# A gated state-space layer and a mixture of experts on eight cores: projections, bounds and a check moved to other places in the queues

## The chip, the cores and the metric

The kernel runs on the eight NeuronCores of one Trainium2 chip, as one program with the same instructions on every core. Each core computes 256 of the 2048 tokens. The time is that of a whole execution on the device, which is the time of the slowest core, in microseconds; the kernel before was run three times, the median is 78.19 us (77.33 to 78.21). The profile shows one execution in detail, on its slowest core (core 2) and, where asked, on the others.

## What is computed

A layer with adaptive norm has two halves. `mod = silu(c) @ wmod` gives six vectors sa, ca, ga, sb, cb, gb; the gates ga and gb are pushed away from zero to a magnitude of 0.25 at least.

```python
h = layernorm(x) * (1 + ca) + sa
x = x + ga * mamba(h)
h = layernorm(x) * (1 + cb) + sb
x = x + gb * ffn(h)
# mamba: xs, res = split(h @ in_proj.T); u = silu(causal_conv4(xs) + conv_b)
#   dt, B, C = split(u @ x_proj.T); delta = softplus(dt @ dt_proj.T + dt_b)
#   state = exp(delta * A) * state + delta * B * u     (16 states, over the tokens)
#   y = (sum_n state * C + u * D) * silu(res); return y @ out_proj.T
# ffn: 16 experts, 4 chosen by groups and scores, plus a shared one of double width
```

The model width is 128, the inner width 256, and each expert is 128 to 128 to 128. x has the shape 1 x 2048 x 128 and all is float32.

## The kernel before

Each core loads 512 tokens, its own 256 (NEAR, columns 256 to 511) and the 256 before them (FAR). Channels lie on the 128 partitions and tokens in the free dimension; the inner width is two tiles. The fast path counts on strong decay of the states: for each token it takes the first state by a scan over both parts, the second one token back and the others only directly. Beside it the core computes an upper bound of what is left out (`bound_inputs`, `bound_u`, `bound_state` on VectorE, `bound_products` on TensorE), and sums over delta (`check_sums`); `check_decays` makes a number of them, a last product of TensorE adds it over the partitions, and `raise_flag` writes a flag. Every engine reads the flag in `general_path` (L292 to L298); where it is not zero, it runs the general scan over all states. With these inputs it is zero and the general path is skipped by a branch.

The order of the work is written out by hand, one queue per engine, with semaphores between them. The stages are:

- Front (`own_front`, TensorE L454, VectorE L1078, ScalarE `own_run` L719): center x, square, variance, Ln, Exp, normalize and modulate for both parts; tile 0 of the projection is taken by `project` and convolved by VectorE with four taps (`convolve`), tile 1 is projected by four weights already multiplied by the taps (`w_conv1`, L1092, made from `spread_taps`) in `project_conv`; `project_gate` gives z; `front_rows` gives dt, B and C; `project_delta` the input of softplus. `zeros` are products with a zero operand that write to an otherwise unused bank.
- Softplus and scan (`own_scan`): ScalarE does Abs, Exp, a copy and Ln, VectorE adds the pieces (`softplus_lost`, `softplus_base`, `softplus_sum`) into delta; then du, the three terms `y_direct`, `y_one` and the scanned `h_far`, `h_near`. The terms of y are added up in a bank of PSUM by products with the identity (L494 to L498). `setup_res` multiplies the output projection by the gate (w_res), which ScalarE copies out.
- Second norm (`tail`): x and the projected yg and yg_near are centered in one bank, ScalarE squares it (L792), and so on to h, which is split in a high and a low part for three products at reduced format per weight. The weights are split too: ScalarE writes the high parts (`high_weights`, L650), GpSimd the low parts of w_gate in six pieces (L871), VectorE those of w_up in two (L982).
- Experts: nine pairs of units; for each pair TensorE does gate and up (`gate_up`), VectorE multiplies (`expert`, L1255), TensorE does the down product three pairs later (`project_down`). ScalarE weighs the first five pairs (L785) and GpSimd adds them (L887, L893), VectorE weighs and adds the last three (L1276). Between them VectorE does the routing and scales w_down by gb (`scale_down`, L989).

Gate and up of pair q wait until VectorE has multiplied pair q - 2, which sets the banks free. SyncE issues the big loads in the order x FAR, center, x NEAR, setup, projs, w_dt, lates, w_gate, w_up, w_down, and at the end the store; it then waits for the store and after that reads the flag (L312 to L314, L294, L295).

## Time and profile before

| | |
|---|---|
| median of three runs | 78.19 us (77.33 to 78.21) |
| profiled execution | 78.11 us |
| span of its slowest core (core 2) | 76.6 us |
| spans of the eight cores | 73.7 to 76.6 us |
| busy on core 2 | TensorE 61.9 us (81%), VectorE 50.0 (65%), ScalarE 37.7 (49%), GpSimd 15.4 (20%) |
| chain that ended last | VectorE 29%, TensorE 29%, issue 20%, ScalarE 7%, DMA 4% |

The profiled execution took 78.11 us against the 76.6 us from the first to the last instruction of its slowest core. Busy shares are means over stages that have different limits, so the tables by stage, and the order in time, say more than the shares. All products of TensorE go through one helper, L340, and are told apart by their tiles. The granted clock of TensorE is given as a share of its full speed, where 0.50 is the lower of its two levels. Core 2 shows a mean of 0.905, the others 0.926 to 0.953.

### The profile page before, as it was taken

To read this page: it belongs to the slowest core of one execution; us is meant where nothing else is said; L and a number is where in the kernel's file an instruction comes from. 1 tells how busy PE (TensorE), PEld (TensorE's weight loads), DVE (VectorE), ACT (ScalarE), POOL (GpSimd) and SP (SyncE) were. 2 spreads that over 40 slices of the span, in tenths; PEclk is the share of its full clock that TensorE was granted. 3 is DMA by queue.
4 is the path that set the end of the run, shared out by engine and by line. 5 is a ranking of instruction groups with operands and counts; after the bars stand their busy time and mean duration, and the time that the engine had idled before them with its cause. 6 is when DMAs were issued, how large, how long until landed. Compare 5 with 4: busy or idle time off the path is not lost.

```text
span 76.6 us, 1366 instructions; the slowest of 8 cores (73.7 to 76.6 us)
## 1 busy us (share of the span) xinstructions
PE 61.9 (81%) x360; PEld 49.3 (64%) x360; DVE 50.0 (65%) x135; ACT 37.7 (49%) x82; POOL 15.4 (20%) x21
## 2 busy tenths in 40 slices
PE   2989889999999359459998899986999989994000
PEld 2655347889677355015984899975999979982000
DVE  0020668871859899996570079879799989889400
ACT  0624494448979995996001408533187783500000
POOL 3000000000000006979200000014004848520000
PEclk9999999999999975895556999999999999999855
DMA  0959999999800000000000000000000000000030
GB/s 0 192 93 218 288 324 313 298 332 327 311 10 4 0 0 0 0 0 0 0 0 0 0 0 0 0 0 9 4 0 0 0 0 9 0 0 0 3 87 0
DMA packets 2012, 5.40 MB, mean 71 GB/s; under 512 B 337, under 2 KB 1361, under 8 KB 1618
## 3 DMA queue, kind: packets, MB, share of 16 engines
q1 hardware_dynamic: 1712, 5.15, 23.2%
q10 hardware_dynamic: 290, 0.13, 0.7%
q8 instruction: 4, 0.07, 0.4%
q14 instruction: 6, 0.05, 0.3%
HBM read 5.16 MB, written 0.13 MB: 69 GB/s over the span
## 4 chain that ended last, share of the span: by engine, by line
DVE 29%; PE 29%; issue 20%; ACT 7%; DMA 4%; DVEq 2%; SPq 1%; ACTq 0%
PE bank L340 29%; DMA center<-center_in 4%; DVE pair_sum L1276 2%; DVE w_down L989 2%; DVE work L1255 2%; DVE delta L1070 2%; DVE v_base L1056 2%; DVE v_base L1063 2%; ACT work L785 1%; ACT normed L675 1%; ACT routed L785 1%; DVE decayed L1010 1%; DVE bound L1000 1%; DVE rt L1229 1%; DVE pair L1228 1%
## 5 line engine op out<-in xcount | busy, mean ns | idle before, releaser
L871 POOL TENSOR_TENSOR w_gate_lo<-w_gate,w_gate_hi 128x384 fp32r<-128x384 f32 x6 | 7.2, 1224 | 28.3 <-ACT w_gate_hi L650 28.3
L340 PE MATMUL bank<-w_down,work 128*128 128x128 f32 x72 | 9.3, 277 | 0.0
L340 PEld LDWEIGHTS bank<-w_down,work 128*128 128x128 f32 x72 | 8.6, 191 | 0.4 <-issue 0.4
L804 ACT ACTIVATE work<-bank 128x512 f32<-128x512 f32 x9 | 5.5, 609 | 5.2 <-PE bank L340 5.0
L340 PE MATMUL bank<-warm 128*128 128x256 bf16 x42 | 6.8, 316 | 1.3 <-DVE warm L912 1.3
L340 PEld LDWEIGHTS bank<-warm 128*128 128x128 bf16 x42 | 4.5, 115 | 3.6 <-issue 2.4
L1255 DVE TENSOR_TENSOR work<-work,bank 128x512 f32<-128x512 f32 x9 | 6.1, 684 | 0.4 <-DVE bound L1014 0.3
L785 ACT ACTIVATE work<-bank,rt 128x128 f32<-128x128 f32 x16 | 4.6, 376 | 2.4 <-PE bank L340 2.4
L887 POOL TENSOR_TENSOR routed<-routed,work 128x512 f32<-128x512 f32 x3 | 4.3, 1442 | 7.3 <-ACT work L785 7.3
L340 PE MATMUL bank<-h_hi,w_up_hi 128*128 128x256 f32 x18 | 3.8, 295 | 1.3 <-DVE work L1255 1.2
L340 PE MATMUL bank<-h_hi,w_gate_hi 128*128 128x256 f32 x18 | 4.1, 309 | 0.0
L989 DVE TENSOR_TENSOR w_down<-w_down,gb_row 128x768 f32<-128x768 f32 (+2 forms) x4 | 4.0, 1029 | 0.0
L878 POOL TENSOR_TENSOR pair<-rt 128x512 f32<-128x512 f32 x1 | 1.0, 1046 | 14.5 <-DVE rt L1224 14.5
L340 PEld LDWEIGHTS bank<-h_hi,w_up_hi 128*128 128x128 f32 x18 | 2.8, 190 | 1.8 <-issue 1.8
L641 ACT ACT_TABLE_LOAD x2 | 2.6, 1283 | 2.6 <-issue 2.6
L340 PE MATMUL bank<-h,w_conv 128*128 128x253 f32 (+1 forms) x16 | 3.7, 382 | 0.0
L340 PE MATMUL bank<-h_hi,w_gate_lo 128*128 128x256 f32 x18 | 3.6, 282 | 0.0
L340 PE MATMUL bank<-h_hi,w_up_lo 128*128 128x256 f32 x18 | 3.6, 282 | 0.0
L340 PE MATMUL bank<-h_lo,w_gate_hi 128*128 128x256 f32 x18 | 3.6, 282 | 0.0
L340 PE MATMUL bank<-h_lo,w_up_hi 128*128 128x256 f32 x18 | 3.6, 282 | 0.0
L792 ACT ACTIVATE normed<-bank 128x256 f32<-128x256 f32 x1 | 0.4, 385 | 6.3 <-PE bank L340 6.3
L340 PEld LDWEIGHTS bank<-h,w_conv 128*128 128x128 f32 x16 | 2.9, 189 | 0.7 <-issue 0.3
(193 smaller groups left out, 144.4 us busy)
## 6 DMA issues: line engine op xcount, KB each, us to landing
w_gate<-w_gate_in SPq DMA_DIRECT2D x1, 1152.0 KB, 10.1
w_up<-w_up_in SPq DMA_DIRECT2D x1, 1152.0 KB, 13.3
w_down<-w_down_in SPq DMA_DIRECT2D x1, 1152.0 KB, 15.8
lates<-lates_in SPq DMA_DIRECT2D x1, 528.0 KB, 8.0
setup<-setup_in SPq DMA_DIRECT2D x1, 263.0 KB, 5.8
x_sb<-x SPq DMA_DIRECT2D x2, 128.0 KB, 3.8
projs<-projs_in SPq DMA_DIRECT2D x1, 208.5 KB, 6.3
w_mod<-w_mod_in ACTq DMA_DIRECT2D x1, 128.0 KB, 3.2
```

The costliest lines, as they stand in the source:

```text
L340: return nc.tensor.matmul(out, lhsT, rhs, start=start, stop=stop)
L641: nc.scalar.preload_act_table_set("natural_log_exp_and_others")
L785: last = nc.scalar.activation(dst, ps_down[q % DOWN][:, cols], ACT.Copy, scale=rt[:, COMB, s * EXPERTS + e:s * EXPERTS + e + 1])
L804: nc.scalar.activation(sg[:, q % SG_RING], ps_g[q % GU][:], ACT.Silu).then_inc(sg_ready, 1)
L871: G.tensor_sub(w_lo[0][:, units], w_gate[:, units], w_hi[0][:, units]).then_inc(lo_ready, 1)
L887: G.tensor_add(routed[:], routed[:], product).then_inc(routed_ready, 1)
L989: V.tensor_mul(part, part, gb_row[:].unsqueeze(1).broadcast_to([P, units.stop - units.start, P])).then_inc(down_scaled, 1)
L1056: V.scalar_tensor_tensor(v_base[:, :, cols], v_one[:, :, cols], 1.0, v_exp[:, :, cols], ALU.add, ALU.add).then_inc(front_dve[part].sem, 1)
L1063: V.scalar_tensor_tensor(v_base[:, m, cols], ps_pre[part][m][:, cols], dt_b[:, m:m + 1], v_base[:, m, cols], ALU.add, ALU.max).then_inc(fr ...
L1070: V.tensor_add(delta[:, :, cols], v_ln[:, :, cols], v_base[:, :, cols]).then_inc(front_dve[part].sem, 1)
L1255: V.tensor_mul(act_o[:, q % ACT_RING], sg[:, q % SG_RING], ps_u[q % GU][:]).then_inc(raw_ready, 1)
L1276: V.scalar_tensor_tensor(so_far, product, weight, so_far, ALU.mult, ALU.add).then_inc(summed, 1)
```

## The change

No tile and no precision changes; instructions are put in other places, some are added and some left out:

- TensorE, front: the eleven zero products between the norm's products go, two come in behind `project(FAR)`. The taps are spread in two halves. The order behind is in0(FAR), convolution (FAR), in0(NEAR), gate, convolution (NEAR), rows(FAR), rows(NEAR), delta(FAR), B(FAR), delta(NEAR), with the four vectors of modulation moved behind C.
- TensorE, scan: sixteen zero products ahead of the bounds go; four and three come in around `bound_products(1)`, and `bound_products(2)` stands ahead of the skip product. The product of center and x for the second norm is done there already for the fast path, and behind it stand eight products that add zeros to y's bank.
- ScalarE: the Ln and Exp of both parts interleave; A_neg and z come forward; the three absolute values stand between the two SiLUs; Ln of softplus reads the exponential itself; the first cast of w_gate comes behind the copy of w_res.
- VectorE: w_conv1 is made ahead of the near norm; z_C and the gates move behind delta(FAR); bound_u, bound_state and the two sums come earlier; `expert(1)` ahead of the routing's groups; `check_decays` behind expert 5 rather than expert 7.
- SyncE: the flag is read ahead of the wait for the store.

```diff
@@ general_path, store, spread_taps, project_conv
-        def general_path(engine, run):
+        def general_path(engine, run, stored=None):
             engine.wait_ge(flag_ready, 1)
             failed = engine.value_load(flag[0:1, 0:1])
+            if stored:
+                engine.wait_ge(stored, 16)
...
-                    sp.wait_ge(out_done, 16 * (t + 1))
+                    if t == 1:
+                        sp.wait_ge(out_done, 32)
...
-                    mm(ps_taps[:], unit_row[:], taps_row[:]).then_inc(taps_ps, 1)
+                    mm(ps_taps[:, half * OWN:(half + 1) * OWN], unit_row[:], taps_row[:, half * OWN:(half + 1) * OWN]).then_inc(taps_ps, 1)
...
                         pe.wait_ge(conv1_ready, 1)
+                        pe.wait_ge(front_act[NEAR].sem, front_act[NEAR].done(0, "lnv"))
@@ TensorE, own_front
                     mod_vectors(w_mod01, ps_mod01, 2)
-                    zeros(2)
                     variance(FAR)
                     center_x(NEAR)
-                    zeros(5)
+                    spread_taps(0)
                     variance(NEAR)
-                    spread_taps()
-                    zeros(4)
+                    spread_taps(1)
                     project(FAR)
+                    zeros(2)
+                    project_conv(FAR)
                     project(NEAR)
-                    project_conv(FAR)
+                    project_gate().then_inc(res_ps, 1)
                     project_conv(NEAR)
                     front_rows(FAR)
-                    project_gate().then_inc(res_ps, 1)
-                    pe.wait_ge(w_late, 16)
-                    mod_vectors(w_mod, ps_mod, 4)
                     front_rows(NEAR)
                     project_delta(FAR)
-                    pe.wait_ge(mod_ready, 2)
@@ TensorE, own_scan and tail
                     s_wait("cross_prev")
+                    pe.wait_ge(w_late, 16)
+                    mod_vectors(w_mod, ps_mod, 4)
+                    s_wait("u_B")
+                    bound_products(0)
+                    pe.wait_ge(mod_ready, 2)
                     spread(ps_X, 1, cross[:, 1]).then_inc(scan_pe.sem, 1)
                     mm(ps_direct, direct[0:2 * NS].broadcast_to([2 * NS, P]), cross[:, 0]).then_inc(scan_pe.sem, 1)
-                    s_wait("u_B")
-                    zeros(16, bank[7])
-                    bound_products(0)
+                    pe.wait_ge(front_dve[FAR].sem, front_dve[FAR].done(0, "base1"))
+                    zeros(4, ps_wres)
+                    bound_products(1)
+                    zeros(3, ps_wres)
                     setup_res()
+                    bound_products(2)
                     pe.wait_ge(skip_ready, TILES)
                     mm(ps_y[:], ident[:], flat(skip[:]), stop=False).then_inc(scan_pe.sem, 1)
+                    pe.wait_ge(front_dve[NEAR].sem, front_dve[NEAR].done(0, "base1"))
+                    mm(ps_xc2, center[:], x[:, OWN_COLS], stop=False)
+                    add_zeros(8)
                     s_wait("y_direct")
@@ ScalarE, own_run
+                    log_variance(FAR)
+                    square(NEAR)
                     rstd(FAR)
-                    square(NEAR)
+                    log_variance(NEAR)
                     rstd(NEAR)
+                    act.wait_ge(w_scan, 16)
+                    nc.scalar.activation(A_neg[:], A_log, ACT.Exp).then_inc(setup_act, 1)
                     silu_set()
+                    silu(FAR)
+                    act.wait_ge(res_ps, 1)
+                    nc.scalar.activation(flat(z[:]), ps_res[:], ACT.Silu).then_inc(z_ready, 1)
...
-                    high_weights(0)
                     decay(a_one, NEAR, 1, False, a_one_ready)
...
                     nc.scalar.copy(w_res[:].rearrange("p m i l -> p (m i l)"), ps_wres[:]).then_inc(wres_ready, 1)
+                    high_weights(0)
@@ ScalarE, softplus_ln
-                    a_wait(part, "one")
-                    nc.scalar.activation(v_ln[:, :, cols], v_one[:, :, cols], ACT.Ln, scale=-1.0).then_inc(front_act[part].sem, 1)
+                    nc.scalar.activation(v_ln[:, :, cols], v_exp[:, :, cols], ACT.Ln, bias=1.0).then_inc(front_act[part].sem, 1)
@@ VectorE, own_scan, end of it, and the experts
+                    sp_wait("C")
+                    dve.wait_ge(z_ready, 1)
+                    V.tensor_mul(z_C[:], z[:], both(ps_C0, OWN)).then_inc(scan_dve.sem, 1)
+                    setup_gates(link, 0)
                     f_wait(FAR, "delta")
...
+                    bound_u(check, 0)
                     softplus_lost(NEAR)
+                    bound_u(check, 1)
                     softplus_base(NEAR)
...
                     softplus_sum(NEAR)
+                    bound_state(check, 0)
                     f_wait(NEAR, "delta")
                     V.tensor_mul(du[:, :, OWN_COLS], delta[:, :, OWN_COLS], u[:, :, OWN_COLS]).then_inc(front_dve[NEAR].sem, 1)
-                    bound_u(check, 0)
...
-                    bound_state(check, 0)
                     low_up_weights(2)
+                    bound_state(check, 1)
+                    check_sums(check)
+                    bound_state(check, 2)
...
                     expert(t, 0)
+                    expert(t, 1)
                     route_groups(steps, 0)
...
-                        check_sums(check)
+                        bound_state(check, 3)
                     expert(t, 5)
                     if t == 0:
-                        for group in range(2, 5):
-                            bound_state(check, group)
-                    expert(t, 6)
-                    expert(t, 7)
-                    if t == 0:
+                        bound_state(check, 4)
                         check_decays(check)
-                    expert(t, 8)
+                    for q in range(6, PAIRS):
+                        expert(t, q)
```

## Rows read from the trace of the kernel before

**Rows 1.** Spans and mean granted clock of three of the eight cores

```profile
core 1: 73.7 us, clock 0.950
...
core 2: 76.6 us, clock 0.905
...
core 7: 76.0 us, clock 0.952
```

**Rows 2.** End of core 2: timeline, one source line, SyncE's waits (total, times, longest)

```profile
71.63 0.14 DVE L1019 TENSOR_SCALAR flag<-bank 1x1 int32<-1x1 f32 x1
...
L296 PEldq COMPARE_BRANCH  x1: 3762/3762/3762, 72.5 to 72.5; - x1
...
SPq L300 <- PEq L300: 2.1, 1, 2.1
```

**Rows 3.** Chain of waits, then TensorE's timeline, front of core 2 (start, duration)

```profile
11.18 11.35 PE bank L340 x52
...
11.78 3.67 PE L340 MATMUL bank<-h,w_conv 128*128 128x253 f32 x16
...
17.01 0.95 PE L340 MATMUL bank<-cvec,lates 128*128 128x1 f32 x8
...
17.82 1.11 PE L340 MATMUL bank<-u,projs 128*128 128x256 f32 x4
```

**Rows 4.** Timeline of core 2, ScalarE and VectorE in softplus

```profile
18.23 1.28 ACT L641 ACT_TABLE_LOAD   x1
...
22.32 0.63 ACT L708 ACTIVATE normed<-v_one 128x506 f32<-128x506 f32 x1 [0.41 <-ACT v_one L706]
...
23.30 0.68 DVE L1056 SCALAR_TENSOR_TENSOR v_base<-v_one,th 128x506 f32<-128x506 f32 x1
```

**Rows 5.** Timelines: zero products of cores 7 and 2, GpSimd, VectorE on core 2

```profile
8.97 1.27 PE L340 MATMUL bank<-warm 128*128 128x256 bf16 x5
...
23.31 1.97 PE L340 MATMUL bank<-warm 128*128 128x256 bf16 x16
...
29.32 1.56 POOL L871 TENSOR_TENSOR w_gate_lo<-w_gate,w_gate_hi 128x384 fp32r<-128x384 f32 x1 [27.86 <-ACT w_gate_hi L650]
...
30.13 1.30 DVE L1135 TENSOR_TENSOR du<-delta,u 128x512 f32<-128x512 f32 x1
...
38.58 1.35 DVE L982 TENSOR_TENSOR w_up_lo<-w_up,w_up_hi 128x1152 fp32r<-128x1152 f32 x1
```

**Rows 6.** Timeline of cores 2, 2 and 7: y_one's product and the square

```profile
34.30 1.66 PE L340 MATMUL bank<-y_one,projs 128*128 128x512 f32 x2 [0.77 <-DVE y_one L1146]
...
41.89 0.39 ACT L792 ACTIVATE normed<-bank 128x256 f32<-128x256 f32 x1 [6.27 <-PE bank L340]
...
41.34 0.38 ACT L792 ACTIVATE normed<-bank 128x256 f32<-128x256 f32 x1 [3.72 <-PE bank L340]
```

**Rows 7.** Stages, core 2 then core 1: length; busy PE, PEld, DVE, ACT, POOL; clock

```profile
28.00:31.00 3.00, 3.00 (x8) 1.64 (x6) 2.90 (x4) 2.05 (x5) 1.68 (x2) 0.50 0.00 0
...
34.00:38.00 4.00, 3.70 (x12) 2.70 (x12) 2.81 (x6) 1.62 (x2) 2.93 (x3) 0.59 0.00 0
...
38.00:41.00 3.00, 3.00 (x9) 2.46 (x10) 1.51 (x3) 0.00 (x0) 0.00 (x0) 0.50 0.00 0
...
34.00:38.00 4.00, 3.35 (x18) 2.72 (x19) 3.96 (x9) 1.97 (x2) 3.27 (x3) 1.00 0.00 0
```

**Rows 8.** Timeline of VectorE in the expert stage of core 2

```profile
58.05 2.40 DVE L989 TENSOR_TENSOR w_down<-w_down,gb_row 128x768 f32<-128x768 f32 x2
...
60.37 0.67 DVE L993 TENSOR_REDUCE seg<-delta 128x2 f32<-128x506 f32 x1
...
61.56 0.67 DVE L1255 TENSOR_TENSOR work<-work,bank 128x512 f32<-128x512 f32 x1
...
64.28 0.72 DVE L1000 TENSOR_SCALAR bound<-bound 128x2 f32<-128x2 int32 x1
...
67.53 0.69 DVE L1255 TENSOR_TENSOR work<-work,bank 128x512 f32<-128x512 f32 x1 [0.31 <-DVE bound L1014]
```

More of the change, by code:

```diff
@@ L334, in _ @@
                 store(0)
-                general_path(sp, run)
+                general_path(sp, run, out_done)
             @block.tensor
@@ L438, in setup_res @@
                     pe.wait_ge(scaled_ready, 2)
-                    pe.wait_ge(front_dve[FAR].sem, front_dve[FAR].done(0, "base1"))
                     for m in range(TILES):
@@ L452, in zeros, with add_zeros @@
                         mm(out[:, 0:OWN], warm[:].broadcast_to([P, P]), warm[:].broadcast_to([P, OWN]))
+                def add_zeros(count):
+                    for _ in range(count):
+                        mm(ps_y[:, 0:OWN], warm[:].broadcast_to([P, P]), warm[:].broadcast_to([P, OWN]), start=False, stop=False)
                 def own_front():
@@ L558, in tail @@
                         pe.wait_ge(wres_ready, 1)
-                        pe.wait_ge(front_dve[NEAR].sem, front_dve[NEAR].done(0, "base1"))
+                        pe.wait_ge(yg_ready, 1)
                     else:
                         pe.wait_ge(yg_ready, 2)
-                    mm(ps_xc2, center[:], x[:, OWN_COLS], stop=False)
-                    if t == 0:
-                        bound_products(1)
-                    pe.wait_ge(yg_ready, t + 1)
+                        mm(ps_xc2, center[:], x[:, OWN_COLS], stop=False)
                     for m in range(TILES):
@@ L576, in tail @@
                     add_residual(t)
-                    if t == 0:
-                        bound_products(2)
                     route(t)
@@ L675, in rstd @@
                     nc.scalar.activation(v, ps_var[part][:, LOADED[part]], ACT.Ln, bias=eps[:]).then_inc(front_act[part].sem, 1)
+                def rstd(part):
+                    v = sq1[:, LOADED[part]]
                     a_wait(part, "lnv")
@@ L727, in own_run @@
                     nc.scalar.copy(mod[:, 0:2], ps_mod01[:, 0:2]).then_inc(mod_ready, 1)
+                    log_variance(FAR)
+                    square(NEAR)
                     rstd(FAR)
-                    square(NEAR)
+                    log_variance(NEAR)
                     rstd(NEAR)
+                    act.wait_ge(w_scan, 16)
+                    nc.scalar.activation(A_neg[:], A_log, ACT.Exp).then_inc(setup_act, 1)
                     silu_set()
+                    silu(FAR)
+                    act.wait_ge(res_ps, 1)
+                    nc.scalar.activation(flat(z[:]), ps_res[:], ACT.Silu).then_inc(z_ready, 1)
+                    act.wait_ge(setup_act, 1)
+                    nc.scalar.mul(A_neg[:], A_neg[:], -1.0).then_inc(setup_act, 1)
                     act.wait_ge(w_setup, 16)
                     setup_abs()
-                    silu(FAR)
                     silu(NEAR)
-                    act.wait_ge(res_ps, 1)
-                    nc.scalar.activation(flat(z[:]), ps_res[:], ACT.Silu).then_inc(z_ready, 1)
-                    act.wait_ge(mod_pe, 2)
-                    nc.scalar.copy(mod[:, 2:6], ps_mod).then_inc(mod_ready, 1)
                     ln_exp_set()
-                    act.wait_ge(w_scan, 16)
-                    nc.scalar.activation(A_neg[:], A_log, ACT.Exp).then_inc(setup_act, 1)
                     softplus_abs(FAR, 0)
@@ L746, in own_run @@
                     softplus_ln(FAR)
-                    act.wait_ge(setup_act, 1)
-                    nc.scalar.mul(A_neg[:], A_neg[:], -1.0).then_inc(setup_act, 1)
                     softplus_abs(NEAR, 0)
                     softplus_abs(NEAR, 1)
+                    act.wait_ge(mod_pe, 2)
+                    nc.scalar.copy(mod[:, 2:6], ps_mod).then_inc(mod_ready, 1)
                     softplus_exp(NEAR)
@@ L1080, in own_front @@
                     link = Chain(dve, setup_dve)
-                    norm(FAR)
                     dve.wait_ge(mod_ready, 1)
@@ L1111, in own_front @@
                                            ALU.mult, ALU.mult).then_inc(scan_dve.sem, 1)
-                    sp_wait("C")
-                    dve.wait_ge(z_ready, 1)
-                    V.tensor_mul(z_C[:], z[:], both(ps_C0, OWN)).then_inc(scan_dve.sem, 1)
                     return link
@@ L1139, in own_scan @@
                     V.tensor_mul(y_direct[:], du[:, :, OWN_COLS], both(ps_direct, OWN)).then_inc(scan_dve.sem, 1)
-                    bound_u(check, 1)
                     f_wait(FAR, "du_last")
@@ L1286, in tail @@
                     if t == 0:
-                        bound_state(check, 1)
                         low_up_weights(3)
@@ L1295, in tail @@
                     route_masked(steps)
-                    expert(t, 1)
                     expert(t, 2)
```

21 lines of the change are left out of this document (10 added, 11 removed).

## The prediction, made before the change was built

> **What bounds the kernel now.** I read the cores' spans first, since the time is that of the slowest [rows 1]: core 2 ends at 76.6 us, core 7 at 76.0, core 1 at 73.7, with the same program. The run was 78.11 us, 1.51 above core 2's span and 0.08 under the median of the three runs (78.19), so a sum made against 78.11 stands for the median too.
>
> Next the end of the span [rows 2]. The flag is written at 71.63, then TensorE's queue sits in one branch for 3762 ns from 72.5, and SyncE, done with its store and its own branch, waits 2.1 us for TensorE's queue. So the end is flag plus about 5 us, on TensorE's queue.
>
> Then the chain of waits and the timeline backwards. Down to about 46 us it is VectorE in the expert stage [rows 8], with twelve weighted adds last. Ahead lies the second norm, whose square starts at 41.89 on core 2 and 41.34 on core 7 [rows 6]. What parts core 2 from core 1, whose end is 2.9 us earlier, is TensorE's clock: mean 0.59 and 0.50 on core 2 from 34 to 41 us, that is mostly the lower of 1.2 and 2.4 GHz, against 1.00 on core 1 [rows 7]. Core 7 is late for another reason: its front ran 2.0 us behind: its near convolution, its rows and every later step up to y_one stand 2.0 later than on core 2, and its front products are slower (five zero products in 1.27 us, where core 2's come at 0.12 each) [rows 3, 5]. Before that the chain is TensorE without a gap from 11.18 for 11.35 us [rows 3], then VectorE's softplus and scan [rows 4, 5].
>
> **Flag read early: nothing.** SyncE's load moves ahead of the wait for the store and saves some 0.5 us on SyncE, whose slack is 2.1 [rows 2]. If TensorE's branch were short it would count; it doesn't change.
>
> **Front, on core 2.** The convolution of the far part starts at 11.78 because the tap weights are made behind the near modulation, at 10.95. Now they come ahead of the near norm, the taps arrive in halves and the norm chain on ScalarE interleaves; without the zero products I put that start at 10.15. But in front of rows(FAR) TensorE now also has the near projection (0.6) and the gate (1.0, the near rows' four passes took 1.11), so 10.15 + 3.67 + 0.6 + 1.0 = 15.4, and before, the same convolutions ended at 11.78 + 3.67 = 15.45 [rows 3]: no gain up to here. ScalarE now does z, A_neg and the three absolute values between the two SiLUs, pieces of 0.2 to 0.6 us that end near 15.75, against the near convolution's end at 15.45: u1(NEAR) up to 0.2 late, u0 right behind it, done at 16.4 to 16.6.
> The gain is behind it. Rows(NEAR) started at 17.82 since gate and four modulation vectors (0.95) stood before it [rows 3]; both are gone, it starts at 16.5: 1.3 us. Delta(FAR), B(FAR), delta(NEAR) follow with no wait for mod_ready: C is done near 21.1, not 22.5. The moved modulation vectors (0.95) then cost the queue, but X and direct, queued behind them, are not wanted until 29.7. The scalar copy of mod(2:6) is now between the near Abs and Exp and waits for them, 0.4 us, which I count.
>
> **Softplus.** ScalarE's table load moves from 18.23 to 16.4; Abs waits for the product, so Exp(FAR) is at 19.0. Ln(FAR) waited 0.41 for the copy before it; it now reads the exponential. It goes from 22.32 to 20.25 [rows 4]. VectorE had z_C and the gates ahead of lost(FAR) at 23.30; they go behind, so lost(FAR) is at 20.35, nearly 3 us earlier. Most is not kept: the near part waits for ScalarE, whose near v_one ends at 23.65. VectorE fills in z_C, gates, d_far and bound_u, about 2.5 us, so lost(NEAR) starts at 25.5 against 26.66: **1.1 us**. Base, scan and delta(NEAR) keep their durations: delta(NEAR) ends at 28.9.
>
> **du and the pool.** du took 1.30 us for 512 columns, where w_up_lo, with GpSimd at rest, takes 1.35 for 1152, because GpSimd was in w_gate_lo (1.56 for its first piece, 1.22 in the mean) [rows 5]: each holds the other up. The first cast of w_gate goes behind w_res, so GpSimd starts at 32.6 rather than 29.32, and du gets its 0.67 back: **0.6**. bound_u leaves the path ahead of y_direct (0.25), bound_state(0) enters (0.2). So y_one is ready at 32.2, 1.95 ahead.
>
> **The new wait: TensorE in order.** y_one's product can't start when y_one is ready. Bound_state(0) frees bound_products(2) at 29.1; then come these products (0.5), skip (1.1), center times x (0.6), eight zero products (16 took 1.97 [rows 5], so 1.0), y_direct (1.0), y_one (1.05): 34.3 at the full clock. y_one's product ended at 35.96 on core 2 [rows 6]. TensorE, not VectorE, is the bound here. At the half clock these double; TensorE has been idle from 24.1 to 26.4 (bound_products(1) waits for bound_u(1)), and core 2, after an idle gap of the same kind before 27.6, ran all of 28 to 31 at 0.50 [rows 7]. I take one such stretch here as well; at half the clock it costs half its length, and with its fringe I put 1.6: y_one's product ends at 35.9. Then yg, yg_near (1.35) and eight products at full clock, with center and bound_products(1) no longer ahead: the square starts at 38.75 with the low stretch, 37.2 without. Before, it was 41.89 on core 2 and, less its 2.0 of late front, 39.3 on core 7 [rows 6].
>
> **Gap before the second norm.** w_up_lo (1.35), two reduces (0.67 each) and two tiny bound steps have to fit before the norm's product, 2.4 us behind the square. With the low stretch VectorE is done at 40.8 and the product is due at 41.1: hidden. With full clock GpSimd is still in w_gate_lo, w_up_lo waits up to one piece (0 to 1.1) and the last bound step too: 0 to 0.7 late, cover gone. The Trainium skill, "SBUF — State Buffer", section "Who interferes with whom", says that VectorE with two inputs in SBUF and GpSimd reading SBUF exclude each other for a whole instruction; the du row agrees; by that rule alone the move costs one piece where it was not paid before.
>
> **Experts.** bound_products(2) are out from in front of the logits: 0.3 us. Of the swapped expert(1) I count nothing: TensorE's next wait is for the scaled w_down at the same place. The reduces are out from in front of expert 5, which began at 61.56 and now begins 0.7 earlier, but check_decays (64.28 to 67.2, with two steps held by GpSimd, clean 1.95) now stands ahead of expert 6, for which the last gate/up waits [rows 8]. Done in 1.95 to 3.2 us, it lets the last gate/up end 0 to 1.15 later than before; against this expert 8 is no longer behind the check (67.53), and the adds begin when products and GpSimd are done. End of stage 0.25 to 0.65 earlier: I take **0.4**.
>
> **The sum.** Core 2: 41.89 to 38.75 is 3.1, 0.3, 0.4: its span 76.6 becomes 72.8, so it is no longer the last. Core 7: 39.3 to 38.75 is 0.55; zero products out of its slow front 0.3 (five took 1.27 there); 0.3; 0.4. Its span 76.0 becomes 74.45; with 1.51 that is **76.0 us**, 2.7% under 78.11. Limit of what one measurement of this kernel tells from no change: 2%, or 76.6.
>
> **Rivals.** A (0.22): the clock stays up through the chain. For: zero products and bounds fill the waits, and rows show core 1 at 1.00 with 3.35 of 4 us busy. The Trainium skill, "TensorE: Matmul & The Clock Gate", part 1, has activity release the throttle; core 2, low at 3.70 of 4.00 busy [rows 7], does not bear it out so simply. Price: 1.55 less, 0 to 0.7 back for the pool: 74.5 to 75.2.
> B (0.23): a second low stretch, as core 2 had, meets a late core: another 1.6 on the tail, or the check in front of expert 6 costs its whole 1.15: 77.2 to 77.7, within 2%. For: it was there in one core of eight, and the time is a maximum.
> C (0.07), slower: low clock from bound_products(1) to the last w_res product. That is 6.45 us up to y_one and 2.1 in the tail at full clock, 8.55 more at half; less the 1.6 counted, and less 1.6 for a stretch given back, 5.3 more than my forecast: 81.3. It makes the kernel slower than before from 4.4 us of low clock beyond my stretch on (2.2 us of cost). Against it: core 2, the worst here, was at the upper level again between its two low stretches.
> D (0.05): orders changed but a front input (projs, for A_neg ahead of the table load) lands late and gives the front gain back: 1.1 more, 77.1.
> My forecast has 0.43; its own range, by the pool's 0 to 0.7, the check's 0 to 1.15 and 0.3 either way in the front, is 75.3 to 77.0. The range, 74.4 to 78.0, leaves out C, the fringe of A and B and what I have not thought of. Faster by over 2%: nearly all of forecast and A, little of B: 0.62; same (rest of the forecast, B, D) 0.31; slower 0.07.
>
> **What would show it.** Rows(NEAR) at 16.5, lost(FAR) at 20.4, du in 0.67 us, the product of y_one starting later than y_one's release with TensorE's queue full; GpSimd's first piece after 32; check_decays between experts 5 and 6 with a wait of TensorE for expert 6; the end still 5 us behind the flag. I am wrong if the slowest core's square isn't earlier than 41.3, or if the expert stage grows.

## The result, and the profile after

**Slower.** The changed kernel took 80.5 us in the median of four runs (80.24 to 80.83), the kernel before 78.2 beside it (77.33 to 81.63); the ratio is 1.0335, with a 95% interval of 1.024 to 1.043. Forecast were 76.0 us in a range of 74.4 to 78.0; slower had a chance of 0.07. Comparisons, this ratio among them, use only executions in which no die was disturbed and that took at most 1.5% more than the quickest of their kernel.

The experiments ran on four chips, each beside executions of the kernel before on the same chip: runs 1, 2, 3 and 12 on the first, 6 to 9 on the second, 4, 10 and 11 on the third, 5 on the fourth. A median there is that of all executions, and "compared" marks those that may be compared. On which chip the changed kernel itself ran is not known, and it was not run beside the experiments.

First the spans, as before. This is the view of the cores of the changed kernel, in its profiled run of 80.24 us:

```profile
core 0: 78.7 us, clock 0.914
core 1: 72.9 us, clock 0.949
core 2: 73.1 us, clock 0.905
core 3: 78.7 us, clock 0.913
core 4: 73.6 us, clock 0.905
core 5: 74.3 us, clock 0.910
core 6: 73.0 us, clock 0.948
core 7: 74.4 us, clock 0.909
```

Two kinds of core stand side by side with nothing between them: six at 72.9 to 74.4, two at 78.7. The forecast for core 2 was 72.8 and for core 7 74.45; they took 73.1 and 74.4. Had all eight been so, the time would have been near 76. In its three other executions the late cores were 2, 4 and 5, then 1 and 3, then 6: 8 of 32 in all, at 78.7 to 79.3, a different set each time, and never none.

Where they lose it stands in TensorE's timeline of the front (start, duration, products). First core 2, a quick core of the changed kernel:

```profile
4.50 0.67 PE L343 MATMUL bank<-x_sb,center 128*128 128x256 f32 x2
...
7.63 0.67 PE L343 MATMUL bank<-normed,ones 128*128 128x256 f32 x2
...
9.97 1.95 PE L343 MATMUL bank<-h,w_conv 128*128 128x253 f32 x8
...
13.06 1.89 PE L343 MATMUL bank<-h,w_conv 128*128 128x256 f32 x8
...
15.97 1.10 PE L343 MATMUL bank<-u,projs 128*128 128x256 f32 x4 [0.17 <-ACT u L698]
```

And core 0 of the same run:

```profile
4.50 1.11 PE L343 MATMUL bank<-x_sb,center 128*128 128x256 f32 x2
...
9.46 1.22 PE L343 MATMUL bank<-normed,ones 128*128 128x256 f32 x2
...
13.20 3.58 PE L343 MATMUL bank<-h,w_conv 128*128 128x253 f32 x8
...
18.26 1.89 PE L343 MATMUL bank<-h,w_conv 128*128 128x256 f32 x8
...
21.17 1.10 PE L343 MATMUL bank<-u,projs 128*128 128x256 f32 x4 [0.17 <-ACT u L698]
```

Both start the centering at 4.50. Every product of core 0 up to the eighth convolution pass takes 1.7 to 1.8 times as long (the variance at 9.46 takes 1.22, on core 2 at 7.63 it takes 0.67; 3.58 for 1.95), and TensorE is not idle between them. The six that follow at 16.58 take 1.85 where core 2 takes 1.46, and from 18.26 on they take the same. At rows(NEAR) core 0 is 5.2 us behind (21.17 for 15.97), and its square (43.89 for 38.35) and its span are 5.5 and 5.6 behind. So 5.2 of the 5.6 us are lost ahead of the rows. Core 7 before the change had also started at that pace, since its five zero products took 1.27 us [rows 5]. But its convolution's sixteen passes took 3.67, as on core 2 [rows 3]; this is TensorE's timeline of core 7, before:

```profile
13.78 3.67 PE L340 MATMUL bank<-h,w_conv 128*128 128x253 f32 x16
```

It had come up to pace ahead of the convolution.

The record of the clock does not show this. Busy time by stretch on core 0 (length; busy PE, PEld, DVE, ACT, POOL; granted clock; DMA share and GB/s):

```profile
8.00:12.00 4.00, 4.00 (x8) 1.74 (x8) 0.90 (x3) 1.96 (x7) 0.00 (x0) 1.00 1.03 336
12.00:16.00 4.00, 4.00 (x11) 3.05 (x12) 3.26 (x7) 1.18 (x1) 0.00 (x0) 1.00 0.96 318
```

It reads 1.00, TensorE is busy for all of 8.00 us, and eight products fill the first four microseconds, for the eighteen of core 2 in the same stretch. I go by the durations: products that take 1.7 to 1.8 times as long belong to the lower of the two levels, 1.2 GHz. The Trainium skill, "TensorE: Matmul & The Clock Gate", part 1, warns that the recorded events of the clock have been seen to be unreliable on trn2 and asks for a cross-check; the durations were the check here.

On core 2 the middle went as foretold, a little earlier. VectorE and ScalarE, timelines of core 2 after:

```profile
20.03 0.69 DVE L1070 SCALAR_TENSOR_TENSOR v_base<-v_one,th 128x506 f32<-128x506 f32 x1 [0.63 <-ACT v_one L719]
...
24.43 0.69 DVE L1070 SCALAR_TENSOR_TENSOR v_base<-v_one,th 128x512 f32<-128x512 f32 x1
...
27.90 0.69 DVE L1152 TENSOR_TENSOR du<-delta,u 128x512 f32<-128x512 f32 x1
...
30.57 0.68 DVE L1161 TENSOR_TENSOR y_one<-y_one,a_one 128x512 f32<-128x512 f32 x1
...
35.46 0.69 DVE L1169 TENSOR_TENSOR yg<-z,bank 128x512 f32<-128x512 f32 x1 [2.90 <-PE bank L343]
...
38.35 0.38 ACT L806 ACTIVATE normed<-bank 128x256 f32<-128x256 f32 x1 [3.76 <-PE bank L343]
```

lost(FAR) is at 20.03, lost(NEAR) at 24.43, du takes 0.69, y_one is ready at 31.25; then VectorE waits 2.90 us ahead of yg for TensorE, which is in its queue: the new wait of the forecast. It is there on every core (2.5 to 3.3).

The expert stage did not shorten. From the square to the first output it was 29.33 us on core 2 before and is 29.57 after, 29.59 on core 0. TensorE's waits on core 2 after (total, times, longest):

```profile
PE bank L343 <- DVE work L1272: 1.7, 2, 1.4
PE bank L343 <- DVE w_down L1003: 1.5, 1, 1.5
```

and the timelines of GpSimd and VectorE there:

```profile
48.43 1.04 POOL L892 TENSOR_TENSOR pair<-rt 128x512 f32<-128x512 f32 x1 [11.24 <-DVE rt L1241]
...
48.88 1.15 DVE L1003 TENSOR_TENSOR w_down<-w_down,gb_row 128x512 f32<-128x512 f32 x1
...
59.84 1.20 DVE L1024 TENSOR_TENSOR decayed<-decayed,bound 128x2 f32<-128x2 f32 x2
...
61.89 1.28 DVE L1272 TENSOR_TENSOR work<-work,bank 128x512 f32<-128x512 f32 x2 [0.31 <-DVE bound L1028]
```

The scale of w_down takes 1.15 where it took 0.68 before, and two steps of two columns take 1.20 together.

### The profile page after: what moved, and what is told of

Its sections match the earlier page's. It is cut to its first block, busy times and chain, and to the rows that moved or that the text cites. A ratio compares the mean times of both kernels' runs of the same rounds, so it can differ in the third digit from the quotient of the medians.

```text
span 78.7 us, 1351 instructions; the slowest of 8 cores (72.9 to 78.7 us)
## 1 busy us (share of the span) xinstructions
PE 66.2 (84%) x352; PEld 52.2 (66%) x352; DVE 50.4 (64%) x135; ACT 37.3 (47%) x82; POOL 13.9 (18%) x21
## 3 DMA queue, kind: packets, MB, share of 16 engines
q1 hardware_dynamic: 1712, 5.15, 21.9%
## 4 chain that ended last, share of the span: by engine, by line
PE 50%; DVE 21%; issue 13%; ACT 8%; DVEq 1%; ACTq 0%
PE bank L343 50%; DVE work L1272 3%; DVE w_down L1003 3%; DVE pair_sum L1293 2%; DVE decayed L1024 2%; ACT work L818 1%; ACT work L799 1%; ACT routed L799 1%; ACT th L708 1%; DVE v_base L1070 1%; DVE yg L1169 1%; DVE rt L1246 1%; DVE pair L1245 1%; DVE bound L990 1%; ACT v_one L719 1%
## 5 line engine op out<-in xcount | busy, mean ns | idle before, releaser
L885 POOL TENSOR_TENSOR w_gate_lo<-w_gate,w_gate_hi 128x384 fp32r<-128x384 f32 x6 | 5.8, 1003 | 35.2 <-ACT w_gate_hi L659 35.2
L343 PE MATMUL bank<-h,w_conv 128*128 128x253 f32 (+1 forms) x16 | 5.5, 503 | 0.0
L343 PEld LDWEIGHTS bank<-h,w_conv 128*128 128x128 f32 x16 | 4.1, 262 | 0.8
L1003 DVE TENSOR_TENSOR w_down<-w_down,gb_row 128x768 f32<-128x768 f32 (+2 forms) x4 | 4.5, 1144 | 0.0
L343 PE MATMUL bank<-normed,ones 128*128 128x256 f32 x6 | 3.1, 610 | 0.7 <-ACT normed L806 0.6
L1293 DVE SCALAR_TENSOR_TENSOR pair_sum<-bank,rt,pair_sum 128x128 f32<-128x128 f32 x12 | 3.2, 341 | 0.2 <-PE bank L343 0.2
```

What stands on the lines that cost most here:

```text
L343: return nc.tensor.matmul(out, lhsT, rhs, start=start, stop=stop)
L885: G.tensor_sub(w_lo[0][:, units], w_gate[:, units], w_hi[0][:, units]).then_inc(lo_ready, 1)
L1003: V.tensor_mul(part, part, gb_row[:].unsqueeze(1).broadcast_to([P, units.stop - units.start, P])).then_inc(down_scaled, 1)
L1293: V.scalar_tensor_tensor(so_far, product, weight, so_far, ALU.mult, ALU.add).then_inc(summed, 1)
```

## The experiments

**1. All eleven zero products of the front put back** into the changed kernel:

```diff
                     mod_vectors(w_mod01, ps_mod01, 2)
+                    zeros(2)
                     variance(FAR)
                     center_x(NEAR)
+                    zeros(5)
                     spread_taps(0)
                     variance(NEAR)
                     spread_taps(1)
+                    zeros(4)
```

> The changed kernel with the eleven zero products of the front put back (2 ahead of variance(FAR), 5 behind center_x(NEAR), 4 ahead of project(FAR)), all else as changed. Theory Z (without these products TensorE stays at its lower clock through the front on some cores, as on cores 0 and 3, where the first eight convolution passes take 3.58 us instead of 1.95): no core's first eight passes take over 2.1 us, no span above 75.5 us, time 75.5 to 76.5 us. Rival O (the new order itself, gate and near projection ahead of the near convolution with the interleaved norm, makes some cores late): still one or more cores near 78.7 us, time 80 to 81 us.

Measured: 78.92 us median of six (77.69 to 81.01), beside 80.93 for the kernel before (78.72 to 81.73). None of the six may be compared, so the times give no verdict, and they lie above the 75.5 to 76.5 that I had expected. In the profiled execution all cores made the first eight passes in 1.95, starting at 10.45 to 11.43, and the latest span was 76.4, on one of two cores with a mean clock of 0.82. In one of the other executions two cores were at 79.2 and 79.5 with the mean clock of the late kind (0.911): 2 cores of 48, where the changed kernel had 8 of 32. So with the products such cores came out rarer, but not ruled out. That this chip has fewer of them whatever the kernel is a rival that these counts leave open.

**2. The kernel before, without those eleven products**, the counter-experiment:

```diff
-                    zeros(2)
                     ...
-                    zeros(5)
                     ...
-                    zeros(4)
```

> The kernel before with nothing but the same eleven zero products left out. Theory Z: on some cores the front runs at the lower clock up to 16 us, spans of 79 to 82 us there, time 81 to 83 us, 4 to 6% slower than before. Rival O: no such core, time 77.5 to 78.2 us, as the products fill waits only.

Measured: 84.05 us median of five (84.0 to 84.72), all above the seven executions of the kernel before on the same chip (78.72 to 81.73), and more than the 81 to 83 that I had expected. Compared, with one execution each, it is 84.72 against 78.72. TensorE's timeline of its core 0, the latest:

```profile
9.63 1.19 PE L340 MATMUL bank<-normed,ones 128*128 128x256 f32 x2 [0.70 <-ACT normed L664]
...
14.63 4.89 PE L340 MATMUL bank<-h,w_conv 128*128 128x253 f32 x16
```

The convolution starts at 14.63, and takes 4.89 for the 3.67 of [rows 3]; on the eight cores it started at 12.1 to 14.7 and took 4.6 to 5.2. Leaving out the products needs no other part of the change to cost this much, and it costs in two ways. Five cores (0, 2, 4, 6 and 7) were at half the pace up to the convolution, like the late cores of the changed kernel. The three others were at full pace there (0.67 for a variance), but lost it just ahead of the convolution, which the record shows here: their granted clock from 12 to 16 us is 0.65 to 0.72.

**3. Only the first seven put back** (two ahead of variance(FAR), five behind center_x(NEAR)), the base of most runs below:

```diff
+                    zeros(2)
                     variance(FAR)
                     center_x(NEAR)
+                    zeros(5)
```

> The changed kernel with only the first seven zero products put back (2 and 5), not the four ahead of project(FAR). Theory Z, as before the latest cores rose at 9.6 to 10 us, behind the first seven: as with all eleven, 75.3 to 76.3 us, up to 0.4 less since the four products (0.6 us) no longer stand ahead of project(FAR). If all eleven are needed: one or more cores near 78.7 us, time above 80.

Measured: 77.56 us (77.05 to 77.93), where I had expected 75.3 to 76.3. Compared, 77.36 and 77.93 stand against one execution of the kernel before with 78.72: 1.0 to 1.7% less, which is within the 2% that tell from no change. All cores took 1.95 for the first eight passes, and the spans of the profiled execution lie between 74.3 and 75.8.

The distance to the median of all executions of the kernel before (80.93) is larger, because that kernel has late cores of another kind, which the prediction did not count. Run 12 below, whose TensorE queue is that of the kernel before, was traced with two of them: cores 3 and 5 have a quick front and are then at the lower level in the second norm. Core 3 by stretches:

```profile
34.00:38.00 4.00, 3.32 (x8) 2.13 (x8) 3.01 (x6) 2.00 (x2) 3.27 (x3) 0.50 0.00 0
38.00:41.00 3.00, 3.00 (x11) 2.64 (x11) 1.70 (x4) 0.00 (x0) 0.00 (x0) 0.50 0.00 0
```

Their squares are at 42.80 and 42.99, against 40.04 on core 2 there, and they end at 78.9 and 79.4 with a mean clock of 0.887. On the first three chips 14 of the 21 executions of the kernel before have a core with such a span (78.5 or more) and mean clock (0.88 to 0.89). The changed kernel and the kernels built on it have none, and in the changed kernel's trace all eight cores are at 1.00 from 38 to 48 us. So the change takes away one kind of late core and brings in another.

The seven products cost a core something that was quick anyway: the passes start at 11.1 to 11.5 on most cores here, at 10.0 to 10.7 on the six quick ones of the changed kernel. And they don't shorten the slow start itself: on cores 4 and 6, which begin at half the pace, the passes start at 12.9 and 13.3. What they do is end it ahead of the passes. TensorE's timeline of core 4 of run 3:

```profile
8.63 1.27 PE L343 MATMUL bank<-warm 128*128 128x256 bf16 x5
9.83 0.78 PE L343 MATMUL bank<-taps_row,unit_row 1*128 1x256 f32 x2
...
12.92 1.95 PE L343 MATMUL bank<-h,w_conv 128*128 128x253 f32 x8 [0.20 <-DVE w_conv L1106]
```

**4. Two alone** (the first line of that diff), **and 5. five alone** (the second).

> The changed kernel with two zero products ahead of variance(FAR) put back and nothing else. Theory that a gap behind the centering keeps TensorE at half rate on some cores: two products close the gap ahead of variance(FAR) and not the one behind center_x(NEAR), so that one to three cores in each run still show 3.6 us for the first eight passes of the convolution and a span of 78.5 to 79: median 80.3 to 80.7. Rival, that any product in the front's first gap is enough: all cores show 1.95 us, the slowest span is 75 to 76, and the median 77.4 as with seven.

Measured: 79.31 (78.12 to 81.1; kernel before 80.58), none of it fit to be compared. Cores 6 and 7 of the profiled execution took 3.52 and 3.58 for the first eight passes and ended at 79.6 and 79.1; over four executions 3 cores of 32 were of the late kind, and two executions had none. Neither the theory (late cores in each) nor the rival (none) is met.

> The changed kernel with five zero products behind center_x(NEAR) put back and nothing else: the other half of the run with two. Theory, that the hole behind center_x(NEAR), in which TensorE waits for the variance to be squared and for the taps, is what holds cores that start at half rate there until 13 to 16 us: with five products in it every core shows 1.95 us for the first eight passes of the convolution, the slowest span is 74.5 to 76, and the median 77 to 78. Rival, that the number of products counts wherever they stand: five are more than two and fewer than seven, so one core in a run at most shows 3.4 to 3.6 us, and the median lies at 78 to 79.3.

Measured: 80.7 (80.32 to 81.1; kernel before 78.2); compared, 80.81 and 80.59 against 76.89, 77.21 and 77.7. Here my theory of one hole fell: core 4 of the profiled execution took 3.46 for the eight passes and ended at 79.3, and 7 cores of 32 were late, where the changed kernel had 8. The rival (a mere count) is not borne out either, as five came out worse than two, though on another chip. TensorE's timeline of that core 4:

```profile
8.13 1.27 PE L343 MATMUL bank<-warm 128*128 128x256 bf16 x5
9.34 1.22 PE L343 MATMUL bank<-taps_row,unit_row 1*128 1x256 f32 x2
...
14.22 3.46 PE L343 MATMUL bank<-h,w_conv 128*128 128x253 f32 x8
```

The five stood in place without a gap and the pace stayed at half behind them. On cores 5 and 6 of the same execution, which had begun alike, it came up right behind the five: the two products of taps took 1.02 and 0.91 in place of 1.22, and the eight passes 1.95.

Both sets stand in the fronts of runs 3 and 6 to 11. In the traces of these seven runs one core of 56 took more than 1.95 for the eight passes (core 4 of run 10, 3.36), against 2 of 8 in the changed kernel, 2 of 8 in run 4 and 1 of 8 in run 5. Outside the traces only the span tells a late core. None of the 32 cores of run 3 reached 78.5. In runs 6 to 11 the span says less, since these kernels are quicker behind the front: core 3 of one execution of run 11 ended at 77.2, 3.4 us behind the next of its die, and may have been one. What in the products brings the clock up was not found, only that behind both sets half pace in the passes was rare.

**6. Experts as before, on top of run 3**: expert 1 again behind the routing's groups, the check of the decays again behind expert 7.

```diff
-                    expert(t, 1)
                     ...
+                    expert(t, 1)
...
+                    expert(t, 6)
+                    expert(t, 7)
                     if t == 0:
                         check_decays(check)
-                    for q in range(6, PAIRS):
-                        expert(t, q)
+                    expert(t, 8)
```

> Seven zero products back in the front, and in the expert stage expert(1) behind the routing's groups and check_decays behind expert 7, as before; the two sums and bounds stay early. In the changed kernel the time from the square of the second norm to the first out_sb is 29.6 us on undisturbed cores, before it was 29.3. Theory D (VectorE's new order costs: the pool's pair subtraction meets scale_down, 1.15 instead of 0.68 us, and expert 6 waits for the check): 28.6 to 28.9 us here, 0.7 to 1.0 less than with seven zero products alone. Rival T (TensorE alone sets the pace there): 29.5, no change.

Measured: 76.38 (75.38 to 77.01; kernel before 80.67); compared, 76.12 and 75.38 against one of 77.86, which is 2.2 to 3.2% less. The square to the first output is 28.68 on core 2, where run 3, and run 8 on the chip of this run, have 29.57. VectorE's timeline and TensorE's waits, core 2:

```profile
50.49 0.68 DVE L1005 TENSOR_TENSOR w_down<-w_down,gb_row 128x512 f32<-128x512 f32 x1
...
61.31 0.69 DVE L1274 TENSOR_TENSOR work<-work,bank 128x512 f32<-128x512 f32 x1 [0.94 <-ACT work L820]
```

```profile
PE bank L343 <- DVE work L1274: 0.9, 2, 0.6
```

The scale is back at 0.68, the wait for it is gone, that for work is 0.9 for 1.7.

**7. Only expert 1 as before** (the first half of that diff, on top of run 3):

> As with seven zero products back, and only expert(1) put behind the routing's groups again; check_decays stays behind expert 5. If the swap of expert(1) costs through scale_down: square to out_sb 29.2 to 29.3 us, TensorE's 1.5 us wait for the scaled w_down falls to about 1. If the check is all of it: 29.6, no change.

Measured: 77.1 (76.72 to 79.43; compared, 76.97 and 77.22), square to output 29.12: half of the 0.9 is expert 1's, half the check's. TensorE's wait for the scaled w_down, which I had put at 1, is 0.2, and that for work is 2.3 in sum for 1.7.

**8. Without the eight zero products that the change adds** in front of y_direct's product on top of run 3:

```diff
-                    add_zeros(8)
```

> As with seven zero products back, without the eight products that add zeros to y's bank. TensorE in order is what VectorE waits for ahead of yg (2.5 to 3.3 us on all cores): taking 1.0 us at full clock out of the chain starts yg 0.9 to 1.9 us sooner, square likewise, time 0.8 to 1.5 us less, if the clock stays as it is. Rival K (they keep the clock up): the tail's eight w_res products run at the lower clock on some cores, 4 us instead of 2.1, and the time is the same or up to 1.5 us more.

Measured: 76.22 (75.32 to 77.53); compared, 76.3, 75.32 and 76.14 against one of 77.86. VectorE's timeline of core 2:

```profile
35.55 0.69 DVE L1170 TENSOR_TENSOR yg<-z,bank 128x512 f32<-128x512 f32 x1 [1.81 <-PE bank L343]
```

The wait was 3.37 in run 3 on this core and is 1.81 here. From rows(NEAR) to the square the eight cores take 21.55 in the mean. Run 3 takes 22.27, and runs 6 and 7, which ran on the same chip as this one, 21.91 and 22.06: 0.4 to 0.7 saved. From 34 us on the granted clock stayed at 1.00 without the products. Here they only stood in the way.

**9. The gap ahead of the second bounds filled**, on top of run 3:

```diff
-                    zeros(4, ps_wres)
+                    zeros(16, ps_wres)
                     bound_products(1)
```

> As with seven zero products back, and sixteen zero products instead of four in the gap ahead of bound_products(1), in which TensorE waits for bound_u(1). If the low clock from 22 to 33 us comes from this gap: the low stretch ends sooner, yg 1 to 2 us earlier on most cores. If it is there before the gap (single-column products ahead of it) and the products run at the lower clock themselves (12 times 0.21 = 2.5 us against a gap of about 1): yg is 0.5 to 1.5 us later and the time grows by as much, unless the clock rises earlier.

Measured: 77.65 (77.25 to 78.59), the same as run 3 (compared, 77.25 and 77.68 for 77.36 and 77.93). But two cores of the trace differ from all others so far. The view of stretches, core 4:

```profile
25.00:28.00 3.00, 2.70 (x20) 2.18 (x18) 2.97 (x7) 1.14 (x4) 0.00 (x0) 1.00 0.00 0
28.00:31.00 3.00, 2.71 (x17) 1.97 (x17) 2.83 (x8) 2.85 (x6) 0.00 (x0) 1.00 0.00 0
```

and its yg:

```profile
33.04 0.69 DVE L1171 TENSOR_TENSOR yg<-z,bank 128x512 f32<-128x512 f32 x1 [0.23 <-PE bank L343]
```

Cores 4 and 5 kept the upper level throughout, went from rows(NEAR) to the square in 19.7 us and ended at 71.0 and 71.6; the other six took 21.9 to 23.5 and had the low stretch, in spite of the same queue. So the low stretch costs 2.2 to 3.8 us here, and 2.7 if core 2 of the changed kernel (22.4) is set against these two.

**10. More of it, on top of run 11**:

```diff
                     s_wait("u_B")
+                    zeros(8, bank[7])
                     bound_products(0)
                     ...
-                    zeros(4, ps_wres)
+                    zeros(16, ps_wres)
                     bound_products(1)
```

> The run before this one with eight zero products behind the wait for the u of B, ahead of bound_products(0), and sixteen instead of four ahead of bound_products(1). Theory: cores on which TensorE keeps full rate from the rows to the square (two did with sixteen products in one gap, 19.7 us from the rows of NEAR to the square against 21.9) become more, and the slowest core falls: 73.5 to 75 with all of them, the granted clock 1.00 from 22 to 33 us. Rival: filling one more gap moves the low stretch only and does not remove it; the added products then stand ahead of bound_products at half rate and cost 0.5 to 1.3: 76 to 77, with the two kinds of core still side by side.

Measured: 80.22 (79.26 to 81.65), 3.4 over run 11 on the same chip, but none of either may be compared. Theory and rival were each half right. Cores with the clock up did become more: cores 4 and 6 of the trace are at 1.00 from 20 to 48 us, and 18 of 48 cores have a mean clock of 0.97 or more, where run 11 has none above 0.94. On others the low stretch grew, by more than the rival had priced. On core 0 the clock is low from 22 us and beyond 34:

```profile
25.00:28.00 3.00, 3.00 (x10) 1.88 (x11) 2.96 (x10) 2.05 (x6) 0.00 (x0) 0.50 0.00 0
...
31.00:34.00 3.00, 3.00 (x13) 2.60 (x14) 1.50 (x5) 0.00 (x0) 0.00 (x0) 0.50 0.00 0
34.00:38.00 4.00, 4.00 (x14) 2.86 (x13) 3.13 (x6) 3.32 (x5) 1.53 (x2) 0.73 0.00 0
```

Single cores ended at 69.8 to 70.6, the best of any kernel here; others, in the same execution, at 77 to 80. The slowest core of each execution has a mean clock of 0.79 to 0.81, and cores 2 and 3 of the trace, which are such cores, show a granted clock of 0.81 where others have 1.00. The time is that of the slowest.

**11. The three gains together**: the edits of runs 3, 6 and 8 in one kernel.

> The changed kernel with the first seven zero products of the kernel before put back (two ahead of variance(FAR), five behind center_x(NEAR)), expert 1 and the check of the decays where they were before the change, and without the eight zero products that the change adds to expert 0's set. Theory: three losses are independent and add up. The front as in the run with seven products back (first eight passes of a convolution take 1.95 us on all cores); the expert stage 28.7 us from the square to the first output, as in the run with the experts as before; 0.7 to 1.0 less in the scan, as in the run without the added zero products. That gives a median of 75.2 to 75.8, some 3 us under the 78.2 of the kernel before. Rival: the two savings meet each other, as the scan's end and the experts' weights come from the same queue: then the expert stage grows again to 29.2 and the median stays at 76.3.

Measured: 76.79 median of six (75.93 to 78.77), beside 80.58 for the kernel before (79.06 to 81.41). The two sets do not overlap, but none of the six may be compared, so there is no verdict. On cores with a quick front the parts add up:

```profile
core 0: 72.5 us, clock 0.911
...
core 2: 72.1 us, clock 0.915
```

The square to the output is 28.69 on six cores, and VectorE waits 1.8 ahead of yg on cores 0 to 2. The 75.2 to 75.8 that I expected were not reached in the median: cores with a slow start (3 and 6 here, first passes at 13.1 and 13.2, spans 74.1 and 74.0) and two that are late from the scan on (4 and 5, granted clock 0.81 over most of their span, spans 75.0 and 74.8) remain.

**12. The flag read early, alone**, in the kernel before:

```diff
+            if stored:
+                engine.wait_ge(stored, 16)
                 ...
-                    sp.wait_ge(out_done, 16 * (t + 1))
+                    if t == 1:
+                        sp.wait_ge(out_done, 32)
                 ...
-                general_path(sp, run)
+                general_path(sp, run, out_done)
```

> The kernel before with only SyncE's flag read moved ahead of its wait for the store. My reading (the end is set by TensorE's branch of 3.4 to 3.9 us behind the flag): no difference, ratio 0.995 to 1.005; SyncE's branch ends some 0.5 us sooner and its wait for TensorE's queue grows by as much. Rival (the store's end and SyncE's read lie on the path): 0.5 us faster.

Measured: 80.95, beside 80.93; compared, with one execution each, 78.7 against 78.72. SyncE waits less for its store (0.9 for 1.5) and more for TensorE's queue (2.4 to 3.3 on the three cores read, for 2.1 [rows 2]).

## Why the prediction was wrong

**The step that failed** is in the front: "without the zero products I put that start at 10.15", and in the sum for core 7 "zero products out of its slow front 0.3". I priced the zero products by their own durations, as work that goes, and never asked what the products behind them would take without them. For core 2 it was right (9.97). For a core that begins at half the pace it was wrong by 3.0 to 3.3 us at the start of the passes (13.20 and 13.45 for 10.15) and by 1.6 more in the first eight (3.58 for 1.95). The trace before had the sign of it: core 7's five products in 1.27 us [rows 5], and its convolution at full pace behind them (3.67). I read that row as a cost of 0.3, when it was near the place where the slow start ended. Run 2 shows the cost of leaving the products out, on one chip and with nothing else changed. Runs 1 and 3 agree from the other side, but were set beside a changed kernel that may have run on another chip.

Both signs that the prediction named for being wrong came up: the slowest core's square is at 43.89, not earlier than 41.3, and the expert stage grew.

**The rivals.** C had low clock make the kernel slower, by 81.3, but placed it from bound_products(1) to the tail. In the changed kernel the low stretch began ahead of that, at 22 us on core 2, and no core had it in the tail; the 5.6 us of its late cores were lost in the front. So C's place is wrong and its nearness to 80.5 is chance. A (clock up throughout) occurs in the traces on two cores of run 9 and two of run 10, none of the changed kernel. B and D didn't come up in the changed kernel; a second low stretch that meets the tail is what the late cores of the old order have (run 12).

**Right, or off in size only:**
- Flag: nothing, as forecast (run 12).
- rows(NEAR) at 16.5: 15.97 on core 2; lost(FAR) 20.35: 20.03; lost(NEAR) 25.5: 24.43, because VectorE's filling, 2.5 in my sum, took 2.0 from 22.41 on (the copy of the modulation waited 0.57 where I had counted 0.4); du 0.67: 0.69; GpSimd's first piece 32.6: 31.42.
- TensorE in order as the new wait: right, 2.90 us on core 2. Y_one's product ended at 35.35, forecast 35.9; the square at 38.35, forecast 38.75. The low stretch was mis-sized: I took 1.6, run 9 gives 2.7, and the earlier steps paid for the rest. The eight added zero products, 1.0 in my queue, cost 0.4 to 0.7 of the path to the square, and buy nothing (run 8).
- Ahead of the second norm: w_up_lo took 1.68 for 1.35 in GpSimd's company and the norm's product still did not wait for it: hidden, as forecast.
- **Experts: wrong in sign.** Logits 0.3 and experts 0.4 should have made 29.33 into 28.63; it became 29.57. "Of the swapped expert(1) I count nothing" failed: the scale of w_down moved into the 1.04 us of GpSimd's product for the pairs at 48.43, took 1.15, and TensorE waited 1.5 for it: 0.45 (run 7 against run 3). The check ahead of expert 6 cost 0.44 (run 6 against run 7) where I let it pay 0.4 back in the end. I had the last gate/up 0 to 1.15 late for it; TensorE's longest wait there was 1.4. With both undone the stage is 28.68, so the rest of the change is worth 0.65 there.
- Core spans: 72.8 forecast for core 2, 73.1 measured; 74.45 and 74.4 for core 7. They agree since the earlier middle makes up for the experts.

The Trainium skill, "SBUF — State Buffer", section "Who interferes with whom", was weighed ahead of the second norm and not at the scale of w_down, where the same rule bit: both inputs in SBUF and a GpSimd instruction that reads SBUF. The rows agree with it (0.68 alone, 1.15 in company).

## What to carry to other kernels

A product that computes nothing is to be priced by what the products behind it take without it, on the core that starts worst, and not by its own duration. Check the clock by the durations of a product that recurs, since the record of the clock can read full over a stretch at half the pace; and where the time is a maximum over cores, ask of each step what the core with the worst start does there. A two-input step moved on VectorE must be laid against GpSimd's timeline at its new place.

## What the hardware showed that I had not expected

- Half the pace can outlast 12 us of a busy TensorE: core 0 of the changed kernel from 4.50 to beyond 16.58, busy 3.91 to 4.00 of each 4 us, with the granted clock at 1.00 in the record. It ended late in the first eight passes of the convolution or in the six products behind them (3.36 to 3.58 for those eight on such cores, 1.89 for the second eight).
- Which cores are late so differs from execution to execution of one program: 8 of 32 in the changed kernel, in four executions with four different sets. On the chips of the experiments it was 2 of 48 with all three sets of zero products, none of 32 in run 3, 3 of 32 with two products and 7 of 32 with five. As each count is from one chip, they don't rank the variants, and how much is the chip's is open.
- More zero products aren't safer: with twenty more in two gaps of the scan (run 10) some cores ended at 70 and others at 80. The latest have a mean clock of 0.79 to 0.81; what parts the others is open.
